# Reversed chunks moved two at a time in a two-layer image mixer, and a reordered output stage

## What was changed

In the scan, `backwards` describes two chunks (four for the rates) of the reversed direction with a negative step, so that one transfer moves what two (four) did. A batch's order on SyncE becomes: partial sums of the next batch, loads, rates (one axis per batch), stores. The skip term is no longer added by GpSimd into `sc_toff`; VectorE adds it to the result, as a second addition after the one that frees the PSUM tile. In the last stage the residual of channels 0 to 127 moves from an identity product on TensorE to an addition on VectorE; channels 128 to 191 are computed as two 64-column products, one for each 112 tokens of the block, into PSUM partitions 0 to 63 and 64 to 127, copied by ScalarE and stored by two transfers; the order lets the statistics run up to three blocks ahead, with `nrm`, `stats` and `mv` doubled.

```diff
-            return c + 1 if P == 0 else 0
+            return c + 1 - SECOND if P == 0 and c >= SECOND else 0
+
+        def adds_after(n):
+
+            P, c = unit(n)
+            return n >= 0 and (P == 0) == (c < SECOND)
+
+        def visits(n):
+
+            return len([k for k in range(n + 1) if adds_after(k)])
...
+        def backwards(dram, P, c, n=2):
+
+            image = dram.rearrange("(w h) c -> w h c", h=SIDE)
+            first, last = SIDE - 1 - c, SIDE - 1 - c - n
+            rows = slice(first, last if last >= 0 else None, -1)
+            return image[:, rows] if P == 0 else image[rows].rearrange("w h c -> h w c")
...
-                for j in range(2):
-                    sp.dma_start(u[P][s][back, j], chunk(u_dram[1], P, c + j, 1)[:, 0:XW]).then_inc(sem, 16)
+                sp.dma_start(u[P][s][back], backwards(u_dram[1], P, c)[:, :, 0:XW]).then_inc(sem, 16)
                 sp.dma_start(bz[P][s][there].rearrange("p j t n -> p j (t n)"), two_chunks(bc_dram, P, c)[:, :, values(P)]).then_inc(sem, 16)
-                for j in range(2):
-                    sp.dma_start(bz[P][s][back, j].rearrange("p t n -> p (t n)"), chunk(bc_dram, P, c + j, 1)[:, values(P + 2)]).then_inc(sem, 16)
+                sp.dma_start(bz[P][s][back].rearrange("p j t n -> p j (t n)"), backwards(bc_dram, P, c)[:, :, values(P + 2)]).then_inc(sem, 16)
...
-                for j in range(2):
-                    sp.dma_start(chunk(dram, P, c + j, 1), y[P][s][back, j]).then_inc(stored[P][s], 16)
+                sp.dma_start(backwards(dram, P, c), y[P][s][back]).then_inc(stored[P][s], 16)
...
+            def load_rates(P, g):
+
+                after(sp, rates_ready, g - 1)
+                c = g * CHUNKS
+                image = u_dram[0].rearrange("(w h) c -> w h c", h=SIDE)[:, :, XW:UW]
+                forwards = image[:, c:c + CHUNKS] if P == 0 else image[c:c + CHUNKS].rearrange("w h c -> h w c")
+                sp.dma_start(raw[g % 2][there, P], forwards).then_inc(rates_in[g % 2], 16)
+                sp.dma_start(raw[g % 2][back, P], backwards(u_dram[1], P, c, CHUNKS)[:, :, XW:UW]).then_inc(rates_in[g % 2], 16)
+
+            def load_first(P, batch):
+
+                s, c, twin = batch % 2, 2 * batch, NBATCH - 1 - batch
+                sp.wait_ge(stored[P][twin % 2], (stores_ahead(twin) + 1) * 2 * 16)
+                sp.wait_ge(first_blank, PAIRS * 2)
+                if batch > MIDDLE + 2:
+                    done(sp, y_ready, (c - 3) * PAIRS + P)
+                sp.dma_start(first[P][s][there], two_chunks(first_drams[P], P, c)).then_inc(first_in[P][s], 16)
+                sp.dma_start(first[P][s][back], backwards(first_drams[P], P, c)).then_inc(first_in[P][s], 16)
...
             for batch in range(NBATCH):
-                if batch % 2 == 0 and batch // 2 + 2 < NG:
-                    load_rates(batch // 2 + 2)
                 for P in range(PAIRS):
+                    if MIDDLE < batch < NBATCH - 1:
+                        load_first(P, batch + 1)
                     if batch + NBUF - 1 < NBATCH:
                         load(P, batch + NBUF - 1)
+                if batch // 2 + 2 < NG:
+                    load_rates(batch % 2, batch // 2 + 2)
                 if 0 <= batch - AHEAD_AT < NB:
                     ahead.load_block(sp, batch - AHEAD_AT, z_dram)
-                if MIDDLE + 1 < batch + 1 < NBATCH and batch > MIDDLE:
-                    for P in range(PAIRS):
-                        load_first(P, batch + 1)
...
-                after(pool, added[P], additions(n) - 1)
-                pool.tensor_tensor(skip[:], buffer(u, n)[:, 0:DI], ds[:, 0], ALU.mult).then_inc(skipped, 1)
-
-            def add_skip(n):
-
-                P, c = unit(n)
-                done(pool, toff_ready, n)
-                pool.wait_ge(skipped, c + 1)
-                pool.tensor_tensor(toff[P][:], toff[P][:], skip[:], ALU.add).then_inc(added[P], 1)
...
-                elif P == 0:
-                    add_skip(n)
...
-                if (n - 1) % PAIRS and (n - 1) // PAIRS >= SECOND:
-                    pe.wait_ge(visited, (n - 1) // PAIRS + 1 - SECOND)
+                if adds_after(n - 1):
+                    pe.wait_ge(visited, visits(n - 1))
...
-                if P == 0 or c < SECOND:
+                if adds_after(n):
+                    dve.tensor_tensor(mine, yd_ps[:, 0:DI], toff[P][:], ALU.add).then_inc(visited, 1)
+                    if P == 0:
+                        dve.wait_ge(skipped, c + 1)
+                        more = skip[c % 2][:]
+                    else:
+                        wait_first(dve, P, c // 2)
+                        more = first[P][c // 2 % 2][:, c % 2]
+                    dve.wait_ge(visited, visits(n))
+                    dve.tensor_tensor(mine, mine, more, ALU.add).then_inc(y_ready[P], 1)
+                else:
                     dve.tensor_tensor(mine, yd_ps[:, 0:DI], toff[P][:], ALU.add).then_inc(y_ready[P], 1)
-                else:
-                    dve.tensor_tensor(mine, yd_ps[:, 0:DI], toff[P][:], ALU.add).then_inc(visited, 1)
-                    wait_first(dve, P, c // 2)
-                    dve.wait_ge(visited, c + 1 - SECOND)
-                    dve.tensor_tensor(mine, mine, first[P][c // 2 % 2][:, c % 2], ALU.add).then_inc(y_ready[P], 1)
...
-        acc, nrm = S.sb2("acc", [TOK, NG, DI], NACC), S.sb("nrm", [TOK, NG, DI])
-        stats, mv = S.sb("stats", [TOK, NG, 6]), S.sb("mv", [TOK, NG, 2])
+        acc, nrm = S.sb2("acc", [TOK, NG, DI], NACC), S.sb2("nrm", [TOK, NG, DI])
+        stats, mv = S.sb2("stats", [TOK, NG, 6]), S.sb2("mv", [TOK, NG, 2])
...
-                sp.wait_ge(o_ready, (n + 1) * KC)
-                for oc in range(KC):
-                    tokens = slice(n * LEN, (n + 1) * LEN)
-                    sp.dma_start(out[CHANNELS_OF[oc], tokens], x[rows(oc), oc, tokens]).then_inc(stored, 16)
+                sp.wait_ge(o_ready, n + 1)
+                sp.dma_start(out[0:CA, n * LEN:(n + 1) * LEN], x[:, 0, n * LEN:(n + 1) * LEN]).then_inc(stored, 16)
+                sp.wait_ge(rest_ready, n + 1)
+                for g in range(NG):
+                    sp.dma_start(out[CA:C, n * LEN + g * TOK:n * LEN + (g + 1) * TOK], rest[side(g), n]).then_inc(stored, 16)
...
+            def residual(n):
+                mine = x[:, 0, n * LEN:(n + 1) * LEN]
+                dve.wait_ge(projected, n + 1)
+                dve.tensor_tensor(mine, o_ps[n % 2][:], mine, ALU.add).then_inc(o_ready, 1)
...
-            for n in range(N):
+            for n in range(2):
                 moments(n)
                 scales(n)
+            moments(2)
+            for n in range(N):
+                if n + 2 < N:
+                    scales(n + 2)
+                if n + 3 < N:
+                    moments(n + 3)
+                gate(n)
                 if n:
-                    gate(n - 1)
-            gate(N - 1)
+                    residual(n - 1)
+            residual(N - 1)
...
-                for oc in range(KC):
-
-                    after(pe, o_ready, (n - 2) * KC + oc + 1)
-
-                    pe.matmul(o_ps[s][oc][:], ident[rows(oc), rows(oc)], x[rows(oc), oc, n * LEN:(n + 1) * LEN], start=True, stop=False)
-                    pe.wait_ge(g_ready, n + 1)
-                    for k in range(IK):
-                        ins = pe.matmul(o_ps[s][oc][:], wo[:, k, CHANNELS_OF[oc]], gated[s][:, k], start=False, stop=(k == IK - 1))
-                    ins.then_inc(projected, 1)
+                after(pe, rest_ready, n - 1)
+                for g in range(NG):
+                    tokens = slice(n * LEN + g * TOK, n * LEN + (g + 1) * TOK)
+                    pe.matmul(rest_ps[s][side(g)], ident[side(g), side(g)], x[side(g), 1, tokens], start=True, stop=False)
+                pe.wait_ge(g_ready, n + 1)
+                for k in range(IK):
+                    for g in range(NG):
+                        ins = pe.matmul(rest_ps[s][side(g)], wo[:, k, CA:C], gated[s][:, k, g * TOK:(g + 1) * TOK], start=False, stop=(k == IK - 1))
+                ins.then_inc(rest_projected, 1)
+                after(pe, o_ready, n - 1)
+                for k in range(IK):
+                    ins = pe.matmul(o_ps[s][:], wo[:, k, 0:CA], gated[s][:, k], start=(k == 0), stop=(k == IK - 1))
+                ins.then_inc(projected, 1)
...
+            def take_rest(n):
+                act.wait_ge(rest_projected, n + 1)
+                act.copy(rest[:, n], rest_ps[n % 2][:]).then_inc(rest_ready, 1)
+
+            for n in range(2):
+                deviate(n)
+                normalise_tokens(n)
             for n in range(N):
-                if n + 1 < N:
-                    deviate(n + 1)
+                if n + 2 < N:
+                    deviate(n + 2)
                 affine(n)
-                if n + 1 < N:
-                    normalise_tokens(n + 1)
+                if n + 2 < N:
+                    normalise_tokens(n + 2)
                 if n >= 2:
```

(91 more changed lines are left out.)

## What the kernel has to compute

```python
xs = jnp.stack([x0, x1, x0[:, ::-1], x1[:, ::-1]], axis=2)
...
ys = _ssd_chunk_scan(xs_h, dt, A, Bs, Cs, R) + xs_h * Dmat
...
y = ys[:, :, 0] + ys[:, ::-1, 2] + unT(ys[:, :, 1]) + unT(ys[:, ::-1, 3])
y = y.reshape(B, H, W, d_inner)
mu = y.mean(-1, keepdims=True)
var = y.var(-1, keepdims=True)
y = (y - mu) / jnp.sqrt(var + 1e-05) * out_norm_g + out_norm_b
y = y * z
return jnp.einsum('bhwd,cd->bhwc', y, out_proj_w)
```

## Baseline

| what | value |
|---|---|
| median of 3 runs | 1136.87 us (1133.06 to 1144.03) |
| the profiled execution's own time | 1135.09 us |
| span of its slowest core (core 7) | 1133.3 us |
| spans of the 8 cores | 1114.3 to 1133.3 us |
| mean granted TensorE clock of the cores | 0.922 to 0.931 |
| GpSimd, 560 to 1020 us: addition of the skip term (L1516) | x28, 999 ns each |
| GpSimd, the same stretch: addition of the partial sum (L1524) | x24, 998 ns each; idle before it 29.6 us, 29.5 us of it ended by the load of `sc_first` |
| VectorE, the same stretch: products in `sc_m`, `sc_toff`, `sc_state`, `sc_y` | 842, 552, 548, 557 ns; the second addition (L1750) 769 ns |
| GpSimd, the same stretch: `sc_xdt`, `sc_xdd`, `sc_kept` | 835, 867, 839 ns |
| last stage, one block at 1081.7 us: ScalarE | root 0.30, affine 1.40, normalisation 1.30, two copies 0.58 us |
| last stage: TensorE transposes 0.80 us, 128-channel products 1.30 us; GpSimd 1.81 us; loads of 336 KB, two a block | |

### Profiler output for the unedited kernel

One profiled execution on the slowest core, in us unless ns is written; L12 is line 12 of the kernel. 1 busy time (PEld: TensorE's weight loads), 2 busy tenths in 40 slices (PEclk: granted clock), 3 DMA queues, 4 the chain that ended last, 5 costly groups with the idle time before them and its releaser, 6 DMA issues. The chain is left out here.

```text
span 1133.3 us, 33756 instructions; the slowest of 8 cores (1114.3 to 1133.3 us)
## 1 busy us (share of the span) xinstructions
PE 944.1 (83%) x13774; PEld 817.9 (72%) x13774; DVE 587.5 (52%) x1004; ACT 516.0 (46%) x1125; POOL 523.2 (46%) x571
## 2 busy tenths in 40 slices
PE   2299996989896968999844999999899788898298
PEld 1277775989895955777743888888798778796176
DVE  1622221011135735888982566666567566677463
ACT  2144442434433315779853544444444334341385
POOL 2310000000005034764512999999968667688341
PEclk9999998889897978999986999999989889899599
DMA  9266687688705001243664654666645565552871
GB/s 179 79 176 190 183 199 170 224 212 204 204 2 160 1 9 65 77 152 115 187 190 115 160 136 133 163 163 174 181 109 144 161 171 142 156 165 88 198 193 49
DMA packets 152339, 163.68 MB, mean 144 GB/s; under 512 B 73801, under 2 KB 146089, under 8 KB 150122
## 3 DMA queue, kind: packets, MB, share of 16 engines
q1 hardware_dynamic: 151470, 149.31, 49.2%
q10 hardware_dynamic: 716, 12.21, 4.0%
HBM read 101.55 MB, written 66.46 MB: 148 GB/s over the span
## 5 line engine op out<-in xcount | busy, mean ns | idle before, releaser
L1675 ACT ACTIVATE sc_e<-sc_ps_diff 128x384 f32<-128x384 f32 x224 | 100.0, 503 | 220.3 <-PE sc_ps_diff L1574 219.8
L1613 PE MATMUL sc_ps_yd<-sc_xdt,sc_m 64*56 64x32 f32 x5376 | 167.3, 217 | 29.3 <-DVE sc_y L1745 24.8
L1613 PEld LDWEIGHTS sc_ps_yd<-sc_xdt,sc_m 64*56 64x56 f32 x5376 | 154.6, 132 | 45.0 <-issue 34.1
L1574 PE MATMUL sc_ps_diff<-sc_rates,kernel_span_masks 128*128 128x96 bf16 x2352 | 125.2, 211 | 3.6 <-ACT sc_e L1675 1.7
L1574 PEld LDWEIGHTS sc_ps_diff<-sc_rates,kernel_span_masks 128*128 128x128 bf16 x2352 | 108.7, 101 | 11.3 <-issue 3.2
L110 POOL TENSOR_TENSOR mo_gl<-space,mo_gh 96x1344 fp32r<-96x1344 f32 x1 | 4.4, 4393 | 229.0 <-ACT mo_gh L703 229.0
L1493 POOL TENSOR_TENSOR sc_xdd<-sc_xdt,sc_ecum 128x384 f32<-128x384 f32 x112 | 97.0, 866 | 16.0 <-issue 1.7
L1484 POOL TENSOR_TENSOR sc_xdt<-sc_u 128x384 f32<-128x384 f32 x112 | 94.4, 843 | 20.4 <-PE sc_ps_yd L1613 16.2
L1718 DVE TENSOR_TENSOR sc_m<-sc_e,sc_ps_misc 128x672 f32<-128x672 f32 x112 | 94.3, 842 | 16.0 <-PE sc_ps_misc L1582 16.0
L650 ACT COPY tp_o<-tp_ps_op 56x896 f32<-56x896 f32 x36 | 59.4, 1650 | 88.5 <-PE tp_ps_op L605 88.5
L1745 DVE TENSOR_TENSOR sc_y<-sc_ps_yd,sc_toff 128x384 f32<-128x384 f32 x84 | 46.8, 558 | 100.9 <-POOL sc_toff L1516 37.9
(11 more groups left out here) (209 smaller groups left out, 2191.9 us busy)
## 6 DMA issues: line engine op xcount, KB each, us to landing
sc_u<-u SPq DMA_DIRECT2D x56, 178.5 KB
sc_u<-u SPq DMA_DIRECT2D x112, 89.2 KB
so_y<-y SPq DMA_DIRECT2D x28, 336.0 KB, 9.5
toeplitz<-tables SPq DMA_DIRECT2D x56, 126.0 KB
gated_w<-pr_xo SPq DMA_DIRECT2D x56, 126.0 KB
gated_h<-pr_xo SPq DMA_DIRECT2D x56, 126.0 KB
bc<-space SPq DMA_DIRECT2D x14, 448.0 KB
u<-space SPq DMA_DIRECT2D x14, 448.0 KB
```

The lines of the kernel that those rows point to most:

```text
L1574: ins = pe.matmul(diff_ps[:, t % 2, at * GH:(at + 1) * GH], span_masks.spans(q), rates[g % 2][:, r].rearrange("p x h -> p (x h)"), start=( ...
L1613: ins = pe.matmul(yd_ps[half * HALF:half * HALF + SIDE, cols], m_[P][rows, h], xdt[P][rows, cols], start=True, stop=True)
L1675: act.activation(e[g % 2][:, :, :, at.start:at.stop].rearrange("p x h q -> p (x h) q"), diff_ps[:, t % 2, 0:len(at) * GH].rearrange("p (q ...
```

## Measured

Faster: a run takes 0.98% less time than it did.

The changed kernel takes 1124.41 us (median of 9 runs), the kernel before 1136.87 us (median of 9): a ratio of 0.9902, with a 95% interval of 0.9877 to 0.9927. The prediction was 1092 us, in a range of 1074 to 1115. A few executions further down fell in a slower state of the chip; the ratios and their intervals leave these out.

A forecast was written before the change was run, and what follows sets the result against it. It took GpSimd and TensorE to bound the scan's first half, SyncE's issuing the second, and TensorE the last stage. Gains of 10 + 30 + 5 = 45 us gave 1092 us, range 1074 to 1115.

The forecast's parts named there:

- The first half, predicted at 10 us less from the skip term alone: First half of the scan: without GpSimd's skip-term addition TensorE bounds, 28 pairs going from 7.1 to 6.75 us, about 10 us.
- SyncE's issuing as the bound of the second half: Second half of the scan: SyncE issues 58 transfers for two batches in 32.9 us without a gap; 36 would take about 20.
- TensorE's 27 us for eight units then bounds: Second half of the scan: with SyncE freed and partial sums issued first, TensorE's 27 us for eight units becomes the bound.
- The size of the second half: Second half of the scan: about 226 us now, 189 at best (56 units x 3.37); 30 of the 37 us counted.
- The strongest way to the other side: Scan: backward transfers cost as much as their halves, partial-sum waits stay, VectorE adds 0.2 us a pair: 1150 us; slower 0.03.
- The last stage, predicted at 5 us less: Last stage: period from 4.05 to 3.5 us, ScalarE and loads taking over; 7 us, less perhaps 2 for a longer start.

## Review

### Why the prediction was too hopeful

**The main cause.** The change brought 12 us and not 45 because its new order on SyncE issues the scan's rates (the small loads `sc_raw`, which ScalarE copies and TensorE needs for `sc_ps_diff`) behind twelve other transfers, where they land up to 4.5 us late. With the rates alone moved to the head of their batch, the changed kernel took 1087.06 us in place of 1124.41 (0.9537 of the kernel before in place of 0.9902), and the second half of the scan 184.6 us in place of 214.4. Conversely, the new order alone, added to the kernel before with nothing but the transfers stepping backwards, raised it from 0.9715 to 0.9953 of the time before.

Per core, TensorE waits for the rates 16.4 to 19.8 us in the second half, in five waits or six. The rates' place costs that half 29.8 us. Sixteen of them are idle time: TensorE stood idle 22.9 us in the changed kernel and 6.6 us with the rates at the head (medians of the cores; some small other waits go as the waits for rates come). The other 13 to 14 us go to the clock: after a wait of 3.8 us the granted clock was 0.50 for about 9 us, and a unit took 5.95 us in place of 3.28. In sixty equal windows of each core's second half the clock was below 0.75 for 37 us (median of the cores; 0 with the rates at the head). At 5.95 us in place of 3.28 these 37 us would be worth about 17 us, an estimate, so that the two shares together explain the loss but aren't exact.

The Trainium skill ("TensorE: Matmul & The Clock Gate", Part 1) says that a gate passes all or half of the pulses, by how busy the array has been. The changed kernel's windows agree: the granted clock was 0.50 to 0.52 from 885 to 894 us, behind the wait, and 1.00 from 894 us on, with TensorE busy without a gap between.

**The first half, predicted at 10 us less from the skip term alone: right in size, by luck in part.** The prediction had GpSimd full at 7.1 us a pair, and TensorE taking over at 6.75 us without the addition of the skip term. The half did go from 206.4 to 195.9 us, and GpSimd is no longer full (21.84 of 25 us in place of 24.07). But between two kernels that differ in this half by the skip term only it was worth 4.4 us, once from 202.8 to 198.3 us and once from 200.3 to 195.9. The transfers stepping backwards, which the prediction counted for the second half alone, gave 3.6 us here, and the rates loaded one axis a batch 2.4. TensorE did 3% more instructions in the five windows from 675 to 800 us, which makes a pair 6.9 us and not 6.75 (7.1 x 3237 / 3335). That VectorE now adds twice cost nothing seen: it is busy 19.25 of 25 us.

**SyncE's issuing as the bound of the second half: right, and worth more than the changed kernel shows.** The prediction read 58 transfers issued in 32.9 us without a gap, and forecast that 36 would free SyncE. With the transfers stepping backwards alone, the kernel before went to 0.9715 of its time, and its second half from 206.6 to 188.4 us. In the changed kernel a reversed transfer of twice the size is issued in 0.43 to 0.45 us where nothing holds it up, as long as each of its halves took.

**"TensorE's 27 us for eight units then bounds": the step that failed.** It took the freed SyncE as enough, and looked at who would move ahead in its order, not at who would move back. The diff puts the rates behind partial sums and loads, and their second axis a batch later. Most of the distance could be read ahead: twelve transfers at 0.45 us are 5.4 us, and ScalarE takes the rates in the third unit of the batch, where a unit has 3.3 us. In the changed kernel the twelve took 7.5 us (872.83 to 880.37 us), and the rates were there another 3 us after the issue of their second transfer began (880.90 to 883.92 us), while ScalarE had stood ready for them since 879.99 us. The prediction put this term at nothing. In the first half, with no partial sums ahead of them, TensorE waited for the rates only 2.7 us in four times between 640 and 840 us (core 1); from the middle on, four transfers of partial sums a batch stand ahead of them as well, and the waits grow to 3.9 us. So 30 us were forecast for this half, and it became 7.8 us longer.

**The size of the second half: too large by a third.** The prediction took 226 us for the half, from window edges; from the first to the last addition of a partial sum it is 206.6, and most of the difference is the 15.9 us between the scan and the last stage, which the change leaves as they are (16.0). With the rates at the head of their batch it falls to 184.6, a gain of 22 us and not 30. TensorE's 27 us for eight units do bound it then: 184.6 / 56 = 3.30 us a unit, with TensorE busy 24.96 of 25 us from 875 us on.

**The strongest way to the other side** (a reversed transfer as dear as its halves, with waits for partial sums left over) did not come: the fall to 0.9715 with the transfers stepping backwards alone speaks against it. A new wait in place of the old one was not among what the prediction weighed, and it is what happened.

**The last stage, predicted at 5 us less: right in direction, with another bound.** The prediction had ScalarE's 3.3 us of work and the loads take over at a period of 3.5 us. The stage went from 72.2 to 65.0 us, and the period from 4.05 to 3.64 us (one gating product at 1085.15 us, the next at 1088.79). The start did get longer, from about 8.8 to 11.3 us (first addition of GpSimd to first gating product), where the prediction allowed 2 us; but the last four blocks, behind GpSimd's last addition (1100.1 us on core 1), came every 2.5 to 3.0 us. ScalarE is busy 7.83 of the 10 us from 1085 to 1095 and VectorE 9.83, but 3.9 of these are three instructions of two elements a partition. The timeline of a block in the kernel after:

```profile
1085.50 2.14 POOL L1839 TENSOR_TENSOR so_acc<-so_y 112x768 f32<-112x768 f32 x1 [1.50 <-ACT so_nrm L1934]
...
1086.38 1.28 DVE L1862 SCALAR_TENSOR_TENSOR so_shift<-so_mv,so_rstd 112x2 f32<-112x2 f32 x1
...
1087.70 1.31 ACT L1934 ACTIVATE so_nrm<-so_acc,so_shift,so_rstd 112x384 f32<-112x384 f32 x2 [0.72 <-DVE so_shift L1862]
...
1088.79 0.82 DVE L1872 TENSOR_TENSOR so_gated<-so_gated,oi_z 128x672 f32<-128x672 f32 x1
...
1089.15 2.14 POOL L1839 TENSOR_TENSOR so_acc<-so_y 112x768 f32<-112x768 f32 x1 [1.50 <-ACT so_nrm L1934]
...
1089.53 0.38 DVE L1867 TENSOR_TENSOR kernel_x<-so_ps_o,kernel_x 128x224 f32<-128x224 f32 x1
...
1089.83 0.15 DVE L1858 RECIPROCAL so_rstd<-so_std 112x2 f32<-112x2 f32 x1
1090.02 1.28 DVE L1862 SCALAR_TENSOR_TENSOR so_shift<-so_mv,so_rstd 112x2 f32<-112x2 f32 x1
...
1091.23 1.01 DVE L1846 BATCH_NORM_STATS2 so_stats<-so_acc 112x6 f32<-112x384 f32 x2
```

Two elements a partition take 1.28 us, and end at 1091.30, just when GpSimd's addition does (1089.15 + 2.14 = 1091.29). The rows close a ring: GpSimd's addition (2.14 us) ends and VectorE's `so_shift` with it, ScalarE normalises (1.31 us, after a wait for `so_shift`), and GpSimd's next addition begins when that is done (after a wait for `so_nrm`): 2.14 + 1.31 and some 0.2 us between are the 3.65 us from 1085.50 to 1089.15. So the period is that of three engines waiting for each other in turn, and not of one that is full. No run took a link out of the ring, so this is read from the rows alone. With the last stage of before put back, the stage took 72.6 us in place of 65.0, but how much of this reaches the kernel's time stayed open (0.9918 against 0.9902, with intervals that overlap).

### What to carry to other kernels

When one engine issues all transfers in program order, a change of that order has to be read from the side of what moves back: for each transfer, how long after its new issue it lands, and when its reader takes it. A transfer that is small and seldom (the rates: two in a batch of 18) can stop everything, and in this case five stops of some 4 us cost a core 16 us of idle TensorE and nearly as much again by its clock. Parts of a change should be timed alone, also where the sum comes out as forecast: here one part was worth 31 us and another took most of it back, and the 10 us that were forecast for a third were the work of three.

### What the runs showed of the hardware that was not expected

A VectorE instruction of two elements a partition with two inputs in SBUF took 0.16 us at 1107.13 us, when GpSimd had finished its last addition, and 1.28 us while such an addition ran, ending together with it:

```profile
1107.13 0.16 DVE L1862 SCALAR_TENSOR_TENSOR so_shift<-so_mv,so_rstd 112x2 f32<-112x2 f32 x1
```

The reverse is seen too: GpSimd's addition took 2.14 us where it began under VectorE's gating product (also two inputs in SBUF), against 1.81 us otherwise; 1088.79 + 0.82 = 1089.61, about 0.4 us after GpSimd's start. The addition with one input in PSUM (L1867) took 0.38 us beside it and was not held. The Trainium skill ("SBUF — State Buffer", "SBUF: two separate sides") states that a VectorE instruction with two SBUF inputs and a GpSimd instruction that reads SBUF lock the port pair that they share, each for its whole length; the small instruction held until 1091.30 us, the addition begun under the gating product and the addition from PSUM that wasn't held agree. No run here moved one of the two instructions apart from the other, so this is read from their times alone.
